# Expert stage: the order of VectorE's work in a slot, and aggregating instructions for mean and variance

**Profile.** How to read it: one execution, slowest core, us unless ns; L and a number is a source line. 1 busy time by engine, 2 the same in 40 slices (tenths; PEclk the granted TensorE clock), 3 DMA queues, 4 the chain that set the end, 5 groups by cost and what they waited for, 6 DMA issues and landing times. The chain is left out here.

```text
span 1702.1 us, 35471 instructions; the slowest of 8 cores (1683.4 to 1702.1 us)
## 1 busy us (share of the span) xinstructions
PE 1506.7 (89%) x12978; PEld 1022.3 (60%) x12978; DVE 1264.4 (74%) x2603; ACT 1042.0 (61%) x1547; POOL 456.7 (27%) x617
## 2 busy tenths in 40 slices
PE   5749999898999999999968989958888884988898
PEld 2327777676777777777755545526666663555555
DVE  6776676576777677767658979888888884678777
ACT  3534555454555555555546669838888883767776
POOL 1000222122122222222238701014545553021110
PEclk9989999999999999999989989969999995899999
DMA  8899999999999999999920000000000000111112
GB/s 247 219 226 235 222 229 242 198 236 223 236 225 235 229 238 227 231 234 245 217 43 1 1 1 1 1 1 2 2 3 3 2 3 1 47 41 50 40 54 58
DMA packets 150349, 210.66 MB, mean 124 GB/s; under 512 B 64420, under 2 KB 113192, under 8 KB 150050
## 3 DMA queue, kind: packets, MB, share of 16 engines
q1 hardware_dynamic: 121196, 113.70, 29.2%
q10 hardware_dynamic: 28982, 94.69, 23.8%
HBM read 178.03 MB, written 3.80 MB: 107 GB/s over the span
## 5 line engine op out<-in xcount | busy, mean ns | idle before, releaser
L514 PE MATMUL p_large<-tile_x,p_matrices 128*128 128x240 f16 (+5 forms) x1440 | 424.6, 295 | 2.8 <-DMA tile_x<-p_pix_x 2.8
L516 PE MATMUL p_large<-tile_x,p_matrices 128*128 128x240 f16 (+5 forms) x1440 | 424.6, 295 | 0.0
L515 PE MATMUL p_large<-tile_x,p_matrices 128*128 128x240 f16 (+5 forms) x1440 | 424.5, 295 | 0.0
L487 POOL TENSOR_TENSOR x<-x,p_small_part 128x336 f32<-128x336 f32 x47 | 43.0, 914 | 565.9 <-ACT p_small_part L642 554.7
L588 ACT ACTIVATE p_matrices<-taps 128x1920 f16<-128x1920 f16 x96 | 172.3, 1795 | 36.6 <-issue 36.5
L514 PEld LDWEIGHTS p_large<-tile_x,p_matrices 128*128 128x128 f16 x1440 | 144.8, 101 | 50.8 <-issue 2.9
L516 PEld LDWEIGHTS p_large<-tile_x,p_matrices 128*128 128x128 f16 x1440 | 140.9, 98 | 48.3
L515 PEld LDWEIGHTS p_large<-tile_x,p_matrices 128*128 128x128 f16 x1440 | 140.9, 98 | 47.9
L686 DVE BATCH_NORM_STATS2 p_part<-p_y 128x6 f32<-128x448 f32 x96 | 60.2, 627 | 124.1 <-PE p_means L566 80.7
L1790 POOL TENSOR_TENSOR a_p_lo<-a_p_f,a_p_hi 128x384 f16<-128x384 f32 x128 | 114.3, 913 | 131.0 <-ACT a_p_f L1641 130.3
L514 PE MATMUL p_small<-p_pix_x,small_taps 128*128 128x336 f16 (+2 forms) x480 | 126.9, 280 | 24.0 <-DVE p_pix_x L666 12.5
(11 more groups left out here) (357 smaller groups left out, 4016.3 us busy)
## 6 DMA issues: line engine op xcount, KB each, us to landing
taps<-lines ACTq DMA_DIRECT2D x186, 480.0 KB, 8.8
x_c<-in_x_pix SPq DMA_DIRECT2D x48, 448.0 KB, 8.7
small_taps<-small_lines SPq DMA_DIRECT2D x48, 416.0 KB, 6.9
tile_x<-p_pix_x SPq DMA_DIRECT2D x285, 56.0 KB
p_x_in<-in_x_pix SPq DMA_DIRECT2D x40, 392.0 KB
m_gates<-gates SPq DMA_DIRECT2D x16, 588.0 KB, 4.8
x<-in_x_rev SPq DMA_DIRECT2D x12, 672.0 KB, 10.6
p_y_rows<-p_y SPq DMA_DIRECT2D x285, 21.0 KB
```

What stands on the lines that cost most here:

```text
L514: pe.matmul(out, t_hi, hi, start=first, stop=False)
L515: pe.matmul(out, t_hi, lo, start=False, stop=False)
L516: return pe.matmul(out, t_lo, hi, start=False, stop=last)
```

**Timings so far.**

| | before |
|---|---|
| median of 3 runs | 1706.05 us (1703.59 to 1731.93) |
| profiled execution's own time | 1703.81 us |
| its span, slowest core | 1702.1 us |
| PE busy in the span | 89% |
| DVE busy in the span | 74% |
| ACT busy in the span | 61% |
| first instruction of the expert stage on DVE | 1424.70 us |
| PE busy from 1500 to 1580 us | 69.47 us of 80 |
| DVE busy from 1500 to 1580 us | 62.77 us of 80 |
| granted TensorE clock, 1440 to 1500 us / 1500 to 1580 us | 0.78 / 0.98 |

**Task.**

```python
def _ln_t(v, eps=1e-05):
    m = jnp.mean(v, axis=-1, keepdims=True)
    s = jnp.var(v, axis=-1, keepdims=True)
    return (v - m) / jnp.sqrt(s + eps)

scores = jnp.einsum('bsd,de->bse', x, gate_w) + gate_b           # 96 channels, 4 experts
probs = jax.nn.softmax(scores, axis=-1)
topk_vals, topk_idx = jax.lax.top_k(probs, TOP_K)                # TOP_K = 2
mask = jnp.sum(jax.nn.one_hot(topk_idx, NUM_EXPERTS, dtype=probs.dtype), axis=-2)
masked = probs * mask
masked = masked / (jnp.sum(masked, axis=-1, keepdims=True) + 1e-09)
h = jax.nn.gelu(jnp.einsum('bsd,edh->ebsh', x, w1) + b1[:, None, None, :], approximate=False)
y = jnp.einsum('ebsh,ehd->ebsd', h, w2) + b2[:, None, None, :]
out = jnp.einsum('bse,ebsd->bsd', masked, y)
...
t = _to_tokens(x)
t = t + _L1_ffn_ref(_ln_t(t), ...)
```

**Patch.** VectorE's list of stages puts `rest` ahead of `weigh`, `softmax` and `statistics`, where it stood behind the statistics of the next tile. The four small instructions `together` (two), `square` and `variance`, each over all four chunks, are replaced by `fold`: one aggregating instruction for each chunk, which gives mean and variance. The shift is made from that mean, GpSimd waits for the four folds, and the tile's semaphore `ready` becomes two.

```diff
-        both = sb("m1_both", [CHUNK, 2, NCHUNK, 3])
-        apart = sb("m1_apart", [CHUNK, 2, NCHUNK])
-        between = sb("m1_between", [CHUNK, 2, NCHUNK])
+        moments = sb("m1_moments", [CHUNK, 2, NCHUNK, 2])
...
-            def together(dve, g):
+            def fold(dve, g):
 
                 u = g % 2
-                dve.wait_ge(stats[u], (g // 2 + 1) * NCHUNK)
-                dve.tensor_tensor(both[:, u], part[:, u, :, 0, :], part[:, u, :, 1, :], ALU.add).then_inc(ready[u], 1)
-                dve.tensor_tensor(apart[:, u], part[:, u, :, 0, 1], part[:, u, :, 1, 1], ALU.subtract).then_inc(ready[u], 1)
-
-            def square(dve, g):
-
-                u = g % 2
-                dve.wait_ge(ready[u], g // 2 * 5 + 2)
-                dve.scalar_tensor_tensor(between[:, u], apart[:, u], 0.25, apart[:, u], ALU.mult, ALU.mult).then_inc(ready[u], 1)
-
-            def variance(dve, g):
-
-                u = g % 2
-                dve.wait_ge(ready[u], g // 2 * 5 + 3)
-                dve.scalar_tensor_tensor(var[:, u], both[:, u, :, 2], 1.0 / C, between[:, u], ALU.mult, ALU.add).then_inc(ready[u], 1)
+                for k in range(NCHUNK):
+                    dve.wait_ge(stats[u], g // 2 * NCHUNK + k + 1)
+                    dve.bn_aggr(moments[:, u, k], part[:, u, k].rearrange("p h s -> p (h s)")).then_inc(folded[u], 1)
...
-                dve.scalar_tensor_tensor(shift[:, u], both[:, u, :, 1], -0.5, rstd[:, u], ALU.mult, ALU.mult).then_inc(shifted[u], 1)
+                dve.scalar_tensor_tensor(shift[:, u], moments[:, u, :, 0], -1.0, rstd[:, u], ALU.mult, ALU.mult).then_inc(shifted[u], 1)
...
-                rounds(compare, SOFTMAX + 1), rounds(keep, SOFTMAX + 2), experts(add, 1), experts(weigh, 0), rounds(softmax, SOFTMAX),
-                tiles(statistics, 0), tiles(together, 0), tiles(square, 0), tiles(variance, 0), tiles(rest, BACK),
+                rounds(compare, SOFTMAX + 1), rounds(keep, SOFTMAX + 2), experts(add, 1), tiles(rest, BACK), experts(weigh, 0), rounds(softmax, SOFTMAX),
+                tiles(statistics, 0), tiles(fold, 0),
                 after_exponent(low_of), tiles(shifts, 1),
...
-                pool.wait_ge(ready[u], g // 2 * 5 + 4)
-                pool.tensor_scalar(var[:, u], var[:, u], LN_EPS, None, ALU.add).then_inc(ready[u], 1)
+                pool.wait_ge(folded[u], (g // 2 + 1) * NCHUNK)
+                pool.tensor_scalar(var[:, u], moments[:, u, :, 1], LN_EPS, None, ALU.add).then_inc(guarded[u], 1)
```

**Forecast.** TensorE was taken as the engine the rest waits on in the expert stage. Waits of 12.4 + 1.4 = 13.8 us, less 2 to 3 us, left 11 us off about 1705 us: 1694 us, range 1688 to 1702.

**Outcome.** The edit saved 1.4% of the run time.

The kernel with the change takes 1690.14 us against 1712.82 us before (medians of 20 runs each); the ratio is 0.9864, 95% interval 0.9837 to 0.989. That is 1.4% faster. The ratio leaves out executions in which the cores of one die ran at a lower clock, such as the longest one after, 1853.69 us; the medians do not.

A forecast was written before the change was run, and what follows sets the result against it.

The forecast's parts named there:

- the forecast's own 1705 us: Starting time of the whole kernel, about 1705 us from two close earlier runs, from which the 11 us gain was taken.
- the low half was late by its place, not by its input: Expert stage, VectorE: subtraction starts at 1539.80 though its high half ends about 1536.98; moving it removes the scores' 12.4 us wait.
- 2 to 3 us were taken off for TensorE running into ScalarE: Expert stage: TensorE then meets its wait for ScalarE's activation (9.8 us, eleven times), giving back 2 to 3 us.
- 1.4 us counted for the turning back: Expert stage: TensorE's turning back waits once for the low half, 1.4 us, counted among the 13.8 us that can go.
- The sum: TensorE's expert-stage waits for the low half: 12.4 + 1.4 = 13.8 us can go, 11 us left after the deduction.
- a few tenths a tile, mostly off the path: VectorE statistics in the expert stage: aggregating instructions take 0.36 us against 0.6 us for the four small ones.
- The way to the other side: Expert stage: VectorE waits for ScalarE's late high half, delaying weighing and TensorE's second products; some 0.5 us in 16 tiles, 1713 us.

**Why the prediction was right in its direction and short in its size.**

**The measured outcome and its cause.** The kernel became 1.4% faster (ratio 0.9864, interval 0.9837 to 0.989); 1694 us was forecast, with a range of 1688 to 1702 us, and the median is 1690.14 us. The forecast gain was 0.7%, half of the measured one: 11 us where the expert stage became 19.4 us shorter. That the time lies within the range is in part luck: taken from the forecast's own 1705 us, 19.4 us would have given 1685.6 us, below the range, but the median before came out at 1712.82 us over 20 runs. The main cause is the place of the low half: TensorE's scores waited 12.4 us for it, and wait 0.3 us after. With that move alone, and the four small instructions kept, the expert stage took 261.2 us, against 276.0 before and 256.6 with the whole change, and the kernel's ratio was 0.9921.

**Right: the low half was late by its place, not by its input.** Its start was read from the timeline as possible 2.8 us earlier, in a hole of 1.22 us ahead of VectorE's weighing of the expert's result with its gate, and there it went, ending before the scores asked for it. That the hole is filled isn't what counts: put behind the weighing instead, with the hole left empty, the low half was still on time, and the stage took 257.1 us. Put behind the next large instruction of VectorE, it made the scores wait 28.1 us and the kernel 2.5% slower (ratio 1.025, interval 1.0188 to 1.0312).

**Wrong: 2 to 3 us were taken off for TensorE running into ScalarE, and 1.4 us counted for the turning back.** The wait for ScalarE's activation went from 9.8 to 10.3 us on the profiled slowest core and from 9.8 to 9.9 us in the median core. ScalarE was idle 57.7 us ahead of its activations before, most of it waiting for TensorE, so it kept up with a shorter tile. The 1.4 us that the turning back waited for the low half did not go: it now waits 1.3 us for the normalising. All listed waits of TensorE in the stage fell from 38.3 to 25.6 us in the median core. And a listed wait undercounts a little: 1.02 us of wait a tile became 1.23 us between turns (14.75 to 13.52 us). Most of the difference is in the listing: products start 0.17 us apart and are listed with 0.33 us each, so that the last one covers 0.16 us of the gap behind it.

**Missing: the clock.** The sum priced a wait by its own length. Before, six of eight cores had three stretches of 3.4 us at half clock (1.2 GHz) in mid-stage, at 1.67 us of lost time each; after, seven cores had none and one had one. That is 5.0 us of the 19.4. The other direction shows it more strongly: with the wait grown to 28.1 us the cores had eleven or twelve such stretches, some of them of 6.8 us, and the stage became 33.2 us longer where the listed waits grew by 13.9 us. With the aggregating instructions alone the wait of the scores only fell to 7.8 us, and still five cores lost all of their mid-stage half-clock stretches and three had one left. Of these stretches only the number was seen to go with the waits; what decides on a single one was not isolated.

**Wrong: the aggregating instructions were called "a few tenths a tile, mostly off the path".** The length was right, since four take 0.35 to 0.36 us, but they were worth 4.6 us of the stage on top of the move (261.2 to 256.6 us). Not VectorE's time was the path, but GpSimd's reciprocal root that follows. With the low half moved alone that root took 3.02 us instead of 1.19 us in three or four of sixteen tiles, as a large subtraction on VectorE now began 0.77 us after it; before, it took 1.19 us there, and that subtraction began after its end. In the tile looked at, VectorE stood waiting 0.92 us for the root, and such a tile mostly took 14.4 us instead of 13.5. With the four small instructions kept and the root started 1.4 us earlier (the addition of epsilon ahead of it left out), the stage took 257.0 us, all but 0.4 us of what the aggregating instructions gave. With the whole change one root in sixteen is still late, on every core; why the aggregating instructions spare the others, at the same gap of 0.77 us, is open.

**The way to the other side didn't occur.** It was that VectorE would stand waiting for the high half with the weighing behind it. VectorE does wait 0.31 us for the high half now, but the weighing still starts behind TensorE's products (0.34 us of idle time), in a hole that was there before.

The two parts alone shortened the stage by 14.8 and 10.4 us, together by 19.4 us: both remove the half-clock stretches, which can be gained only once, and both shorten the same wait.

**What to carry to other kernels.**

Where each engine takes its work in a fixed order, compare for each wait of the limiting engine when the input of the awaited instruction was ready and when it started; if it stood behind work that nobody waits for, move it just ahead of the moment at which it is needed, and no earlier place brought more here (256.6 us against 257.1). Price such a wait above its listed length if the granted clock drops to half in the same stretch, and look at all cores for that, as they differ. When two changes are made at once, time each alone: here their gains overlapped, and the part that looked like saved time on one engine paid through an instruction of another engine that was late less often. Look also at what a move newly puts side by side: here it was what made that instruction late.

**What the runs showed of the hardware.**

- A reciprocal root of 98x4 elements on GpSimd took 1.02 to 1.04 us in the first five tiles of the kernels before and after, 1.19 to 1.20 us in most later ones, 3.02 us in some where VectorE's subtraction of 128x1176 elements with two inputs in SBUF began 0.77 us after it, and 2.08 us where that subtraction had begun 0.16 us before it. With the same gap of 0.77 us other tiles took 1.2 us, so the gap alone doesn't decide it. GpSimd's addition of epsilon to 98x4 elements took 0.23 us with no such subtraction beside it, 1.26 to 1.29 us where one had begun 0.17 us before it, and 1.76 us where one began 0.30 to 0.31 us after it. The Trainium skill, GPSIMD Engine Reference, section Key points, says that GpSimd shares its SBUF interfaces with VectorE, with contention for instructions in a 2-port perf mode or with two SBUF inputs; the trace agrees, as the subtraction beside both is one with two SBUF inputs. That these interfaces are the mechanism was not isolated.
- Four aggregating instructions (98x6 in, 98x2 out) took 0.35 to 0.36 us; the four small arithmetic ones that they replace held VectorE from 0.78 to 1.34 us after the start of the statistics.
- TensorE is listed as busy all through a half-clock stretch, with 8 products started in 2 us against 13 or 14. A busy share alone doesn't show it; the granted clock does.
